# Two embedding tables moved from one-hot lookups on TensorE to gathers issued by GpSimd

## The edit

The list of looked-up tables loses tables 18 and 21, which are gathered in its place. A tile then has four lookup pairs where it had five, and 36 gathers where it had 32; the transposes of a half are in five groups (the last of two tables) where they were in four. The copies of the blocks are dealt out again between ScalarE and VectorE, the order of the first tile is changed (all lookups, then the transposes), and two waits and the table preparation follow the new counts.

```diff
--- before.py
+++ after.py
@@ -38,7 +38,7 @@
 PARTS = 2
 
 
-LOOKED_UP = [2, 4, 6, 7, 8, 10, 14, 16, 18, 21]
+LOOKED_UP = [2, 4, 6, 7, 8, 10, 14, 16]
 GATHERED = [f for f in range(FEATURES) if f not in LOOKED_UP]
 ORDER = LOOKED_UP + GATHERED + [FEATURES]
 NL, NG = len(LOOKED_UP), len(GATHERED)
@@ -80,10 +80,9 @@
 
 
 
-IN_FIRST_TILE = ([0, 1, 2, turned_block(0, 0), turned_block(0, 1), 3, turned_block(0, 2), turned_block(0, 3), 4]
-                 + [turned_block(1, g) for g in range(GB)])
-IN_LATER_TILES = ([0, turned_block(0, 0), 1, turned_block(0, 1), 2, turned_block(0, 2), 3, turned_block(0, 3), 4]
-                  + [turned_block(1, g) for g in range(GB)])
+IN_FIRST_TILE = [0, 1, 2, 3] + [turned_block(u, g) for u in range(SUBS) for g in range(GB)]
+IN_LATER_TILES = ([0, turned_block(0, 0), 1, turned_block(0, 1), 2, turned_block(0, 2), 3]
+                  + [turned_block(0, g) for g in range(3, GB)] + [turned_block(1, g) for g in range(GB)])
 V_BANKS = 3
 
 
@@ -112,7 +111,7 @@
 
 
 def by_scalar(b):
-    return b < LB or (b - LB) % 2 == 0
+    return b < LB or (b - LB) % GB % 2 == 0
 
 
 def build_dlrm_tower(nc, ids, looked_ids, dense, tables, small_tables, w1_pairs, w1_dense, b1, w2, b2, w3, eye,
@@ -280,7 +279,7 @@
             sp.dma_start(staged[WD % STAGES].rearrange("p (h n) -> p h n", h=2), w1_dense
                          ).then_inc(staged_in[WD % STAGES], 16)
 
-            sp.wait_ge(lo_made, W2 + 1)
+            sp.wait_ge(lo_made, WD + 1)
             for n, r in enumerate(ROWS):
                 sp.dma_start(w1_raw[FIRST[n]:FIRST[n] + r], w1_pairs[0:r, KC * n:KC * n + KC, :]).then_inc(w1_in, 16)
             for t in range(1, tiles):
@@ -443,13 +442,10 @@
 
             pe.wait_ge(picks_made, 1)
             spread_ids(0, 0)
-            for pair in range(3):
+            for pair in range(LB):
                 look_up(0, pair)
             pe.wait_ge(eye_in, 16)
-            turn(0, 0, [0, 1])
-            look_up(0, 3)
-            turn(0, 0, [2, 3])
-            look_up(0, 4)
+            turn(0, 0, range(GB))
             pe.wait_ge(spare_zeroed, 1)
             for k in range(BATCHES):
                 if k == BATCHES // SUBS:
@@ -466,8 +462,7 @@
                 look_up(t, 2)
                 turn(t, 0, [2])
                 look_up(t, 3)
-                turn(t, 0, [3])
-                look_up(t, 4)
+                turn(t, 0, range(3, GB))
 
                 if t == 1:
                     pe.wait_ge(lo_made, W1 + 1)
@@ -602,24 +597,24 @@
             act.dma_start(b2_sb[:], b2).then_inc(small_in, 16)
             round_table(2)
             round_table(3)
-            for pair in range(3):
+            for pair in range(2):
                 take_spread(0, pair + 1)
                 block_out(0, pair)
                 round_table(4 + 2 * pair)
                 round_table(5 + 2 * pair)
-            block_out(0, turned_block(0, 0))
-            take_spread(0, 4)
+            take_spread(0, 3)
+            block_out(0, 2)
             block_out(0, 3)
-            block_out(0, turned_block(0, 2))
             round_looked(1)
-            block_out(0, 4)
             take_spread(1, 0)
             round_item(W2, w2_hi[:].rearrange("p k n -> p (k n)"), staged[W2 % STAGES])
             act.wait_ge(summed, 1)
             nc.scalar.copy(wd_hi[:], staged[WD % STAGES][:, 0:UPPER1]).then_inc(hi_made, 1)
+            for g in range(0, GB, 2):
+                block_out(0, turned_block(0, g))
             gram_out(0, 0)
-            block_out(0, turned_block(1, 0))
-            block_out(0, turned_block(1, 2))
+            for g in range(0, GB, 2):
+                block_out(0, turned_block(1, g))
             gram_out(0, 2)
             for t in range(1, tiles):
                 take_spread(t, 1)
@@ -636,13 +631,12 @@
                 take_spread(t, 3)
                 block_out(t, 2)
                 block_out(t, turned_block(0, 2))
-                take_spread(t, 4)
                 if t + 1 < tiles:
                     round_looked(t + 1)
                 block_out(t, 3)
                 round_x(t - 1)
+                block_out(t, turned_block(0, 4))
                 round_pairs(t - 1)
-                block_out(t, 4)
                 if t + 1 < tiles:
                     take_spread(t + 1, 0)
                 layer_out(t - 1, 0)
@@ -650,8 +644,8 @@
                 gram_out(t, 0)
                 layer_out(t - 1, 2)
                 layer_out(t - 1, 3)
-                block_out(t, turned_block(1, 0))
-                block_out(t, turned_block(1, 2))
+                for g in range(0, GB, 2):
+                    block_out(t, turned_block(1, g))
                 layer_out(t - 1, M1)
                 gram_out(t, 2)
                 layer_out(t - 1, M1 + 1)
@@ -761,11 +755,6 @@
             split_table(6)
             split_table(7)
             make_onehots(0, 3)
-            block_out(0, turned_block(0, 1))
-            split_table(8)
-            split_table(9)
-            make_onehots(0, 4)
-            block_out(0, turned_block(0, 3))
             put_x(0)
             dve.wait_ge(staged_in[WD % STAGES], (WD // STAGES + 1) * 16)
             wd_raw = staged[WD % STAGES]
@@ -775,9 +764,11 @@
                        w2_hi[:].rearrange("p k n -> p (k n)"))
             split_item(WD, wd_lo[:], wd_raw[:, 0:UPPER1], wd_hi[:])
             make_onehots(1, 0)
+            for g in range(1, GB, 2):
+                block_out(0, turned_block(0, g))
             gram_out(0, 1)
-            block_out(0, turned_block(1, 1))
-            block_out(0, turned_block(1, 3))
+            for g in range(1, GB, 2):
+                block_out(0, turned_block(1, g))
             gram_out(0, 3)
             for t in range(1, tiles):
                 put_x(t)
@@ -788,7 +779,6 @@
                     split_item(W1, w1_lo[:], w1_raw, w1_hi[:])
                     dve.wait_ge(small_in, 48)
                 make_onehots(t, 3)
-                make_onehots(t, 4)
                 block_out(t, turned_block(0, 3))
                 split_x(t - 1)
                 split_pairs(t - 1)
@@ -798,8 +788,8 @@
                         gram_out(t, 1)
                     if t + 1 < tiles:
                         make_onehot(t + 1, 0, m)
-                block_out(t, turned_block(1, 1))
-                block_out(t, turned_block(1, 3))
+                for g in range(1, GB, 2):
+                    block_out(t, turned_block(1, g))
                 weigh(t - 1, 0)
                 weigh(t - 1, 1)
                 gram_out(t, 3)
```

## The program it belongs to

```python
# B = 2048 samples, F = 26 tables, D = 128; tables have 1,000 to 125,000 rows, all float32
e = jnp.stack([tbl_f[ids[:, f]] for f in range(26)], axis=1)        # (B, 26, 128)
sd = jnp.einsum('bfd,bd->bf', e, dense)
ss = jnp.einsum('bfd,bgd->bfg', e, e)
pairs = ss[:, iu, ju]                                                # upper triangle, 325 pairs
h = jnp.concatenate([dense, sd, pairs, dense], axis=1)               # 607 columns
h = jnp.maximum(h @ W_top1 + b_top1, 0.0)                            # 607 -> 512
h = jnp.maximum(h @ W_top2 + b_top2, 0.0)                            # 512 -> 256
y = h @ W_top3                                                       # 256 -> 1
```

## Where the time went without the edit

| | |
|---|---|
| time, median of 3 runs | 401.88 us (399.72 to 403.56) |
| profiled execution | 400.12 us, span 398.3 us, mean granted clock 0.953 |
| TensorE busy (matmul) | 356.1 us (89%) |
| POOL busy | 266.9 us (67%) |
| VectorE busy | 216.3 us (54%) |
| ScalarE busy | 135.6 us (34%) |
| chain that ended last | TensorE 80%, POOL 10%, issue 5%, DMA 3% |
| dense loads (128 KB), issue to landing | 2.4 us median |

### One profiled run, no edit

One profiled execution on the slowest core, in us unless ns is written; L12 is line 12 of the kernel. 1 busy time (PEld: TensorE's weight loads), 2 busy tenths in 40 slices (PEclk: granted clock), 3 DMA queues, 4 the chain that ended last, 5 costly groups with the idle time before them and its releaser, 6 DMA issues.

```text
span 398.3 us, 14088 instructions
## 1 busy us (share of the span) xinstructions
PE 356.1 (89%) x6304; PEld 324.2 (81%) x6304; DVE 216.3 (54%) x457; ACT 135.6 (34%) x254; POOL 266.9 (67%) x260
## 2 busy tenths in 40 slices
PE   0998449999799999999999999999799998999656
PEld 0897338999689998998889888999689987998455
DVE  5697603864268454755478346845178344853112
ACT  4454101444223443234233432344133332234213
POOL 6888777777777777777777777777775777700000
PEclk9999656999999999999999999999899999999959
DMA  8863524322251224322341226122341224300210
GB/s 233 259 213 125 128 56 148 82 59 55 56 179 52 69 57 140 86 69 56 99 134 52 68 55 183 49 64 54 113 125 41 63 54 149 83 15 4 92 40 2
DMA packets 19600, 36.43 MB, mean 91 GB/s; under 512 B 7036, under 2 KB 12884, under 8 KB 19540
## 3 DMA queue, kind: packets, MB, share of 16 engines
q0 software_dynamic: 8192, 16.79, 16.6%
q1 hardware_dynamic: 9159, 18.03, 13.9%
q10 hardware_dynamic: 2189, 0.70, 0.8%
HBM read 28.42 MB, written 7.09 MB: 89 GB/s over the span
## 4 chain that ended last, share of the span: by engine, by line
PE 80%; POOL 10%; issue 5%; DMA 3%; ACT 1%; ACTq 0%; DVE 0%; POOLq 0%; SPq 0%
PE ps_v L356 19%; PE ps_v L358 17%; PE ps_g L387 13%; POOL rows L316 10%; PE ps_h L400 8%; PE ps_v L372 7%; PE ps_h L401 6%; PE ps_i L336 4%; PE ps_h L417 3%; PE ps_h L436 2%; PE ps_h L442 1%; PE ps_h L409 1%; DMA grams_out<-work 1%; DMA work<-grams_out 1%; DMA rows<-in_tbl,idx 1%
## 5 line engine op out<-in xcount | busy, mean ns | idle before, releaser
L316 POOL DMA_INDIRECT rows<-in_tbl,idx x256 | 266.7, 1042 | 82.4 <-issue 79.6
L356 PE MATMUL ps_v<-onehot,table_hi 128*128 128x256 f32 x640 | 164.0, 294 | 1.2 <-DVE onehot L682 1.1
L682 DVE TENSOR_SCALAR onehot<-spread,rown_sb 128x512 fp32r<-128x512 f32 x320 | 142.5, 499 | 35.6 <-PE ps_v L358 30.5
L358 PE MATMUL ps_v<-onehot,table_lo 128*128 128x256 f32 x640 | 159.7, 287 | 0.0
L356 PEld LDWEIGHTS ps_v<-onehot,table_hi 128*128 128x128 f32 x640 | 124.4, 194 | 6.0 <-DVE table_lo L743 1.3
L358 PEld LDWEIGHTS ps_v<-onehot,table_lo 128*128 128x128 f32 x640 | 124.5, 195 | 0.0
L531 ACT COPY vectors<-ps_v 128x512 f32<-128x512 f32 x72 | 45.0, 639 | 138.0 <-PE ps_v L358 115.4
L387 PE MATMUL ps_g<-vectors 128*32 128x27 f32 x4096 | 59.0, 199 | 11.7 <-issue 10.7
L387 PEld LDWEIGHTS ps_g<-vectors 128*32 128x32 f32 x4096 | 49.3, 115 | 23.2 <-issue 13.9
L726 DVE TENSOR_TENSOR r_lo<-work,r_hi 128x256 fp32r<-128x256 f32 x32 | 13.6, 426 | 66.6 <-ACT r_hi L560 66.6
L372 PE MATMUL ps_v<-eye_sb,rows 128*128 128x128 f32 x256 | 38.5, 286 | 7.7 <-DMA rows<-in_tbl,idx 7.7
(11 more groups left out here) (46 smaller groups left out, 262.6 us busy)
## 6 DMA issues: line engine op xcount, KB each, us to landing
grams_out<-work SPq DMA_DIRECT2D x8, 864.0 KB, 4.1
rows<-in_tbl,idx POOLq DMA_INDIRECT x256
staging<-in_small_tables SPq DMA_DIRECT2D x7, 512.0 KB, 3.9
work<-in_small_tables SPq DMA_DIRECT2D x3, 512.0 KB, 5.7
x<-in_dense SPq DMA_DIRECT2D x6, 128.0 KB, 2.4
work<-grams_out SPq DMA_DIRECT2D x8, 78.0 KB
staging<-in_w SPq DMA_DIRECT2D x1, 512.0 KB, 5.0
work<-in_w_dense SPq DMA_DIRECT2D x1, 512.0 KB, 3.5
```

The source lines that it names most:

```text
L316: nc.gpsimd.indirect_dma_start(rows[u][:, v, :], None, tables[f], bass.IndirectOffsetOnAxis(ap=idx[:, t, u, f:f + 1], axis=0),).then_inc(r ...
L356: nc.tensor.matmul(to, table_hi[:, l, chunk, :], a, start=chunk == 0 and h == 0, stop=False, skip_group_check=True)
L358: last = nc.tensor.matmul(to, table_lo[:, l, chunk, :], a, start=False, stop=chunk == CHUNKS - 1, skip_group_check=True)
L682: last = nc.vector.tensor_scalar(onehot[:, unit % RING, c, :, :], spread[:], rown_sb[:, chunk:chunk + 1], None, ALU.is_equal)
```

## Expected

POOL's gathers were taken as the bound: last start 348.6 plus 43.4, less 4, gives 388 us; adding 1, 2, 0.5, a 31 us tail and 4 for a slower clock gives span about 426.5, time 428 us, range 418 to 437.

## Measured

The kernel now needs 4.7% more time.

The changed kernel takes 420.55 us (median of 4 runs, 420.18 to 421.46), against 401.94 us before (median of 4): a ratio of 1.047, with a 95% interval from 1.0417 to 1.0523. It is slower by 18.6 us. Of seven runs of the kernel before that were taken beside the experiments, two (406.14 and 408.33 us) fell in a slower state and are left out of every comparison; the other five took 399.71 to 404.65 us, median 401.57.

The account below looks back on a forecast made before the run.

Parts of the forecast that it names:

- POOL becomes the pacer, and TensorE's saving turns into a wait: Steady tiles: POOL needs 48.8 us, TensorE about 39 to 41, so TensorE waits some 8 us a tile for second-half rows.
- TensorE's loss of 4.9 us a tile: Each tile: taking out one lookup pair saves TensorE about 4.9 us, with about 0.5 us added for four more transposes.
- Buffers wouldn't hold POOL up: Row buffers: a half is transposed within about 30 us of landing, well before POOL comes back to it.
- POOL has no slack to give: Steady part before the change: POOL issues gathers back to back and waited for TensorE only once, for 0.3 us.
- The cost of a gather, 1.356 us: POOL: each gather costs 1.356 us, from first to last start over 255, so 5.4 us more per tile.
- The term of 43.4 us: POOL, whole run: 32 more gathers add 43.4 us and move its last start from 348.6 to 392 us.
- The relief, put down to fewer one-hots, 4 us: POOL's gathers: a fifth fewer one-hots beside them takes 4 us off, putting the last start at 388 us.
- The road from the last gather to the transposes: After POOL's last start: 1 us for the gather, about 2 to land, 0.5 for its transposes and copy.
- A tail of 31 us: End of the kernel: from the end of the last transposes to the end takes 31 us, as before the change.
- 4 us more for a slow clock: Tail: TensorE's clock, down to 0.75 after waits in an early stretch, makes the tail 4 us slower.
- The rival, that gathers fall back to 1.256 us each and the time stays at 400: POOL: gathers lose most lengthening, 1.256 us each, last start 363 us, time about 400, unchanged; chance 0.04 for within 1%.

## Looking back

### Why the prediction was right on the side and too high by 7.5 us

The forecast was 428 us, 418 to 437, slower; 420.55 us were measured. The main cause is the one that was named: POOL issues the indirect gathers one behind the other, at about 1.3 us each, and the change gives it 32 more of them. With the 32 gathers added alone, ten tables still looked up, the kernel took 425.67 us; with the two moved tables gathered in the first tile only and the rest of the changed kernel kept (28 gathers fewer), 385.54 us; with the changed kernel's gathers cut to half the bytes from the second tile on, 420.75 us. The cost follows the number of gathers and neither their bytes nor the new order (every gather here takes 128 rows, so whether it goes by the gather or by the row isn't shown), and in the changed kernel 91% of the chain that ended last is POOL's gathers and the issue between them.

Step by step:

- **"POOL becomes the pacer, and TensorE's saving turns into a wait": right.** TensorE's wait for gathered rows went from 7.7 to 42.7 us, which is 5.3 us a tile where "some 8" was said, and it waited for the second half's rows, as forecast. Not all of the saving became this wait: TensorE's busy time fell by 20.8 us only (356.1 to 335.3), with its granted clock down from 0.953 to 0.91, and its wait for the low part of the dense input, which VectorE makes, rose from 1.3 to 8.2 us. The saving was worth something only by way of POOL: with and without it, at 288 gathers, 420.55 and 425.67 us.
- **TensorE's loss of 4.9 us a tile: somewhat too high.** The distance between two starts of a lookup pair from which it was read holds a group of four transposes as well, which stays:

```profile
346.41 0.44 PE ps_v L372 x4
```

The forecast time didn't use this term.

- **Buffers wouldn't hold POOL up: right.** No gather of the changed kernel waited for a transpose.
- **"POOL has no slack to give": wrong as it was put.** That POOL waited for nobody showed only that it ran without a pause; it had slack at its end. Before, the last gather started at 348.6 and the span ended 49.7 us later; in the changed kernel, where the end hangs on the last gather, it ends 34.8 us later (418.7 - 383.9). POOL was thus about 15 us ahead of what the end needed, and TensorE set the end. So a last gather that is 35.3 us later makes a span that is 20.4 us longer. The forecast's sum didn't suffer, since it added the tail from the end of the last transposes and not from the last gather.
- **The cost of a gather, 1.356 us: too much.** That was the mean over the whole execution, with the crowded first 72 us in it, where starts lay 1.50 us apart; from 130 us on they lay 1.318 apart. Gathers are added to all tiles, most of them in the steady part, and each measured 1.30 us when added alone. The term of 43.4 us was really 41.6.
- **The relief, put down to fewer one-hots, 4 us: too small, and its cause shown only in part.** The last gather starts at 390.2 with the gathers alone and at 383.9 with the change, so it was 6.3 us. Of these, 3.3 stand already at the 37th gather, the first of the second tile (61.0 against 57.8), where VectorE also splits two tables fewer into a high and a low part (beside such splits a gather takes up to 3.55 us in the kernel before), the order is new, and runs with the same first tile differ by up to 1.4 us; the other 3 come later. That one-hots lengthen gathers is shown: with the changed kernel's one-hots cut from 512 to 16 columns from the second tile on, the kernel took 411.59 us, with the last gather at 375.1. That they alone made the 6.3 us isn't shown. Together these two terms put the last gather at 388 where 383.9 was measured.
- **The road from the last gather to the transposes: nearly right.** 1 us for the gather, 2 to land and 0.5 for transposes were forecast, 3.5 in all; measured from its start it was 387.2 - 383.9 = 3.3 us.
- **A tail of 31 us: right; 4 us more for a slow clock: wrong.** From the end of the last transposes the rest took 31.5 us, against 31.0 before (367.3 to the span's end at 398.3; the "about 397" of the forecast is the end of the last copy and would give less). The granted clock did fall, but it cost little. Of the changed kernel, stretch by stretch, TensorE's busy us, then the clock (1.00 is the level of 2.4 GHz, 0.50 that of 1.2):

```profile
384.00:387.20 3.20, 1.75 (x7) 0.52 0.17 41
387.20:391.00 3.80, 3.80 (x78) 0.50 0.02 6
391.00:395.00 4.00, 4.00 (x206) 1.00 0.02 4
395.00:404.00 9.00, 0.76 (x4) 0.66 0.39 143
404.00:408.00 4.00, 3.95 (x18) 0.50 0.00 0
408.00:418.70 10.70, 7.36 (x55) 0.98 0.01 2
```

And of the kernel before:

```profile
367.30:371.00 3.70, 3.70 (x139) 1.00 0.02 4
371.00:375.00 4.00, 2.85 (x165) 1.00 0.02 4
375.00:383.00 8.00, 0.60 (x3) 0.68 0.45 160
383.00:388.00 5.00, 4.70 (x22) 0.50 0.00 0
388.00:398.30 10.30, 6.98 (x51) 0.99 0.01 2
```

After its waits for the last rows TensorE works at the lower level from 387.2 to 391, and from there to the sending of the products it took 8.2 us (395.37 - 387.2), against 7.2 before (374.5 - 367.3), where the chain reads:

```profile
374.50 3.62 DMA grams_out<-work
```

The second low stretch, after the round trip to DRAM, was there before the change too. So the term was at most about 1 us, if all of that is the clock's, and half of it was given back further on; these 4 us are the largest single miss.

- **The rival, that gathers fall back to 1.256 us each and the time stays at 400: it didn't happen.** In the changed kernel they lay 1.292 us apart from 130 us on. With its one-hots cut to 16 columns from the second tile on they came to 1.258 us there, and the kernel still took 411.59 us; in its first 72 us, where the first tile's one-hots and the table loads stay, the starts lie 1.475 us apart.

Added up: 4.1 us at the last gather, about 0.2 on the road to the transposes, and 4 less 0.5 in the tail make 7.8 us of span, forecast 426.5, measured 418.7.

The Trainium skill, "Perfetto Trace Analysis", section "DMA Instruction — SWDGE (GPSIMD)", says that the profiled end of a DMA issued by GpSimd is the end of writing its descriptors and not of the data's movement. The trace agrees: a gather of 0.947 us (median) landed 2.7 us after its start (median), and with half the bytes the median gather took 944 ns.

### What to carry to other kernels

- An engine that is busy 67% of the span can be the next bound: add the issue time between its instructions before calling it free. Here a gather of 0.95 us cost 1.25 to 1.3 us with the 0.30 us of issue behind it.
- Where work is moved from one engine to another that is nearly as full, price both and look for the slack at the end: POOL was about 15 us ahead, and two tables put its last gather 35.3 us later. Half of that, one table, would by an estimate from these rows end at 348.6 + 17.6 + 34.8 = 401 us of span, against 398.3 before; it wasn't run.
- Price an added instruction by its distance in the part where it is added, not by the mean over the execution.

### What the runs showed of the hardware

A gather's issue is lengthened by VectorE's one-hots, though the two share no buffer and POOL's idle time names no wait for VectorE (in the kernel before 79.6 us of issue in 254 times, 2.5 us for the ids and 0.3 us for TensorE). A stretch of the kernel before, VectorE and then POOL (start, duration, engine, line, what):

```profile
117.81 2.80 DVE L682 TENSOR_SCALAR onehot<-spread,rown_sb 128x512 fp32r<-128x512 f32 x6
120.53 0.69 DVE L696 COPY vectors<-ps_v 128x512 f32<-128x512 f32 x1
121.81 2.34 DVE L682 TENSOR_SCALAR onehot<-spread,rown_sb 128x512 fp32r<-128x512 f32 x5 [0.59 <-PE ps_v L358]
...
118.53 1.24 POOL L316 DMA_INDIRECT rows<-in_tbl,idx  x1 [0.30 <-issue]
120.08 0.95 POOL L316 DMA_INDIRECT rows<-in_tbl,idx  x1 [0.30 <-issue]
121.34 0.95 POOL L316 DMA_INDIRECT rows<-in_tbl,idx  x1 [0.30 <-issue]
122.59 1.25 POOL L316 DMA_INDIRECT rows<-in_tbl,idx  x1 [0.30 <-issue]
```

The gathers at 118.53 and 122.59, which run wholly beside one-hots, take 1.24 and 1.25 us; the one at 120.08, which has one-hots beside its first half and then a copy from PSUM, takes 0.95. Added up over the single instructions of the kernel before from 72 us on, one-hots ran during 80% of the time of the 53 gathers of 1.0 us or more, and during 24% of the time of the 156 shorter ones; in the changed kernel during 60 and 20%. There 48 of 241 gathers take 1.0 us or more, and 9 of 241 with the one-hots cut to 16 columns. The gather at 121.34, with one-hots beside its second half, isn't longer either; which part of a gather is held, the trace doesn't tell.

The Trainium skill, "SBUF — State Buffer", section "SBUF: two separate sides", says that VectorE in a two-port mode locks GpSimd out of the SBUF ports that they share, so that it can't write descriptors. With the changed kernel's one-hots cut from 512 to 16 columns the distance between the starts of gathers fell from 1.292 to 1.258 us, which agrees with a cause on VectorE's side; that it is this lock, no run here shows.

The longest gathers lie beside another work of VectorE, the splits of tables and weights into a high and a low part, which read two buffers in SBUF. Again of the kernel before, VectorE and then POOL:

```profile
24.67 2.35 DVE L743 TENSOR_TENSOR table_lo<-staging,table_hi 128x1024 fp32r<-128x1024 f32 x2
...
76.12 1.76 DVE L743 TENSOR_TENSOR w_lo<-staging,w_hi 128x1536 fp32r<-128x1536 f32 x1 [0.53 <-ACT w_hi L634]
...
24.39 3.55 POOL L316 DMA_INDIRECT rows<-in_tbl,idx  x1 [0.30 <-issue]
...
76.96 1.83 POOL L316 DMA_INDIRECT rows<-in_tbl,idx  x1 [0.30 <-issue]
```

Both gathers end 0.91 to 0.92 us after the split's end (27.94 against 27.02, 78.79 against 77.88), nearly the length of a whole short gather, though one began before its split and the other within it. Of the 23 gathers of 1.7 us or more in the first 85 us of the six traces, 21 lie beside such a split. This is read from the traces; no run here leaves the splits out.

In the steady stretches of the changed kernel TensorE's granted clock is 0.93 to 0.96 on the mean, where it was 1.00 before. One place where it fell, after waits for rows (TensorE's busy us, then the clock):

```profile
240.00:243.00 3.00, 0.88 (x9) 1.00 0.19 45
243.00:246.00 3.00, 0.97 (x4) 0.70 0.25 66
246.00:248.00 2.00, 1.59 (x8) 0.50 0.12 33
248.00:250.00 2.00, 2.00 (x39) 0.50 0.27 66
250.00:252.00 2.00, 2.00 (x64) 0.75 0.25 68
252.00:256.00 4.00, 3.91 (x203) 1.00 0.23 55
```

In the 6 us from 240 on TensorE had less than 2 us of work; the clock went to the level of 1.2 GHz (0.50) in their second half and came back to that of 2.4 GHz (1.00) between 250 and 252. It cost nothing that reached the end, since no gather of this kernel waited for TensorE.
